# Moving attention groups between two matmul stages, with a reordered prologue and last chunk, in a two-layer fused kernel

## The diff under test

Groups: before, units 9 to 143 have one group behind every odd one. After, one group stands behind every unit from 13 to 31 and from 35 to 39, and none behind units 41 to 59, which are the later units of `kvr`; from 61 on all is as before. Ten groups of each of the seven chunks that carry them move. Beside that, the quantising of the second half moves from units 8 and 9 to 10 and 11, the first evacuation of `f2` is split so that its banks are freed ahead of that, `wo` runs seven of its eight steps ahead of its last wait, and `fr` waits a half later. The last chunk has an order of its own for its statistics, evacuations and mixes. In the prologue the weight loads begin once the first query weights have landed, the first heads of attention go before the second preparation, two casts leave, and the loads of chunk 1 go earlier.

```diff
 
-    more = {36: 1}
+    extra = {14, 16, 18, 20, 22, 24, 26, 28, 30, 36, 38}
+    spared = set(range(41, 60))
     steps = []
...
         lo = steps[-1].stop if steps else 0
-        now = (0 if u < 8 else u % 2) + more.get(u, 0)
+        now = int(u >= 8 and (u % 2 == 1 or u in extra) and u not in spared)
         steps.append(range(lo, min(NGRP, lo + now)))
...
     def stage_of(ld):
-        return {19: 0, 20: 1, 21: 3}.get(ld, ld % 5)
+        return {19: 0, 20: 1, 21: 2}.get(ld, ld % 5)
 
...
     HEAD_AT = {2: [0], 4: [1], 6: [2], 7: [3, 4], 8: [5, 6], 106: [7], 108: [8], 110: [9], 112: [10]}
-    QUANT_AT = {**{u: u for u in range(6)}, 8: 6, 9: 7}
+    QUANT_AT = {**{u: u for u in range(6)}, 10: 6, 11: 7}
+    QUANT_LAST = {8 + g: g for g in range(8)}
+    LAST = NCH - 1
     LN_AT = {6 + 2 * k: k for k in range(8)}
...
 
-    P_AT = {49: (0, 0), 55: (0, 1)}
+    P_AT = {51: (0, 0), 58: (0, 1)}
+    TOT_AT = {15: 0, 48: 1}
     F1_AT = {(0, 3): (1, 0), (2, 1): (1, 1)}
...
                 l1_tr(c, 0, u - 20)
-            if u == 34:
+            if u == (34 if c < LAST else 35):
                 for k in range(2):
...
                 at_tr(0, *P_AT[s])
-            if s in (13, 46):
-                m = s // 46
+            if s in TOT_AT:
+                m = TOT_AT[s]
                 ps = take_bank(("tot", m))
...
                     done["u", c, hf, t] = mark(i)
-                    if (hf, t) == (0, 2):
+                    if (hf, t) == (0, 2 if c < LAST else 1):
                         h_tr(c)
...
                         xn_tr(c + 1, XN_AT[hf, t])
+                    if (hf, t) == (1, 2) and c == LAST:
+                        f_bc(c)
                 freed[w] = n["m"]
-            f_bc(c)
+            if c < LAST:
+                f_bc(c)
             if c + 1 < NCH:
...
 
-            for q in range(2):
+            for q in range(2 if c < LAST else 3):
                 take_bank(("kvr", c, q))
...
             kvr(0, 256, 512)
-            take_bank(("kvr", c, 3))
-            kvr(3, 0, 512)
-            after(c, 37)
+            if c < LAST:
+                take_bank(("kvr", c, 3))
+                kvr(3, 0, 512)
+                after(c, 37)
             e.wait_ge(s_mix, 6 * c + 5)
             kvr(1, 256, 512)
-            wk.append(weights(KVR + 1))
-            take_bank(("kvr", c, 4))
-            kvr(4, 0, 512)
-            after(c, 38)
-            after(c, 39)
-            take_bank(("kvr", c, 2))
+            if c < LAST:
+                wk.append(weights(KVR + 1))
+                take_bank(("kvr", c, 4))
+                kvr(4, 0, 512)
+                after(c, 38)
+                after(c, 39)
+                take_bank(("kvr", c, 2))
             e.wait_ge(s_mix, 6 * c + 6)
-            kvr(2, 0, 512)
+            kvr(2, 0 if c < LAST else 256, 512)
+            if c == LAST:
+                take_bank(("kvr", c, 3))
+                kvr(3, 0, 512)
             freed[wk[0]] = n["m"]
+            if c == LAST:
+                wk.append(weights(KVR + 1))
+                take_bank(("kvr", c, 4))
+                kvr(4, 0, 512)
             for q in range(5, 24):
...
             w = [weights(WO), weights(WO + 1)]
-            for un in range(8):
-                p, hf, i = un // 4, (un // 2) % 2, un % 2
-                t = 2 * p + i
-                ps = take_bank(("wo", c, un))
-                if un == 0:
-                    e.wait_ge(s_rw, 8 * (c + 1))
-                for k in range(8):
+            def wo(un, ks):
+                hf, t = (un // 2) % 2, 2 * (un // 4) + un % 2
+                ps = Dps[bank["wo", c, un] % 4]
+                for k in ks:
                     ins = e.matmul(ps[:], rwT[:, k * 512 + t * 128:k * 512 + t * 128 + 128],
                                    ring[w[hf] % RING][:, k * 512:(k + 1) * 512],
-                                   start=(k == 0), stop=(k == 7))
-                done["wo", c, un] = mark(ins)
+                                   start=(k == 0), stop=(k == 7), skip_group_check=True)
+                return ins
+
+            for un in range(8):
+                hf = (un // 2) % 2
+                if un != 1:
+                    take_bank(("wo", c, un))
+                if un == 0:
+                    e.wait_ge(s_rw, 8 * c + 7)
+                    take_bank(("wo", c, 1))
+                    wo(0, range(7))
+                    wo(1, range(7))
+                    e.wait_ge(s_rw, 8 * (c + 1))
+                done["wo", c, un] = mark(wo(un, range(7 if un < 2 else 0, 8)))
                 if un in (5, 7):
...
                 ps = take_bank(("fr", c, un))
-                if un % 4 == 0:
-                    for q in range(2):
-                        k = bank["yh", c, p, q]
-                        e.wait_ge(s_bank[k % 4], k // 4 + 1)
                 for k in range(8):
+                    if un % 4 == 0 and k % 4 == 0:
+                        kb = bank["yh", c, p, k // 4]
+                        e.wait_ge(s_bank[kb % 4], kb // 4 + 1)
                     ins = e.matmul(ps[:], yn[:, k, 2 + t * 128:2 + t * 128 + 128],
...
 
+        e.wait_ge(s_wq[0], 16)
         for k in range(19):
...
                 oc = (u - 36) // 3 - 1
-                if 0 <= oc < 8:
+                if 0 < oc < 8:
                     inv(c, oc)
+            if u == 41:
+                inv(c, 0)
             for s in sched(c, u):
...
                 step(c + 1, s)
-            for q in [0, 3, 2] + list(range(5, 24)):
+            for q in ([0, 3, 2] if c < LAST else [0, 2, 3]) + list(range(5, 24)):
                 oc, m = q // 3, q % 3
...
 
-        def f2_evac(c, p, hf):
+        def f2_banks(c, p, hf):
 
...
                                        ALU.add).then_inc(s_bank[d], 1)
+
+        def f2_stats(c, p, hf):
+
             for i in range(2):
...
             mix(p, xk, CMK)
-            if p:
+            if p and c < LAST:
                 tern_evac(c, 0, 3)
...
         def after(c, u):
-            if u in QUANT_AT:
-                g = QUANT_AT[u]
+            quant = QUANT_AT if c < LAST else QUANT_LAST
+            if u == 7:
+                f2_banks(c, 0, 0)
+            if u in quant:
+                g = quant[u]
                 if g % 2 == 0:
...
                     s_evac(c + 1)
-            if u in (7, 15, 23, 31):
-                f2_evac(c, u // 16, u // 8 % 2)
+            if u == 8:
+                f2_stats(c, 0, 0)
+            if u in (15, 23, 31):
+                f2_banks(c, u // 16, u // 8 % 2)
+                f2_stats(c, u // 16, u // 8 % 2)
             if c == 0 and u in (30, 31):
...
                 mixes(c, 0)
-            if u == 34:
+            if u == (34 if c < LAST else 35):
                 for k in range(2):
...
         prep(0)
-        prep(1)
         for k in (0, 3, 1, 4, 2, 5, 6):
...
         xq16(0, 1)
+        prep(1)
         prep(2)
...
                             xn_evac(c + 1, t2)
-                    if (hf, t) == (0, 3):
+                    if (hf, t) == (0, 3 if c < LAST else 2):
                         h_stats(c)
+                    if (hf, t) == (1, 3) and c == LAST:
+                        f_evac(c)
                     d = d_wait(("u", c, hf, t))
...
                     e.tensor_tensor(xs, Dps[d][:], xs, ALU.add).then_inc(s_bank[d], 1)
-            f_evac(c)
+            if c < LAST:
+                f_evac(c)
             for g in range(8):
...
             for un in range(4):
-                if un < 3:
+                if un < 3 or c == LAST:
                     tern_evac(c, 0, un)
...
         bias_load(slot(8, 2), bsum, 0)
-        e.wait_ge(s_stg, 7)
-        cast(2)
         bias_x(0)
...
                 cast(1)
-
-        for c in range(NCH):
-            if c == 0:
+            if o == 12:
                 load(1, 0)
                 load(1, 1)
+
+        for c in range(NCH):
             for un in range(1, 32):
...
             if c == 1:
+                cast_at(("u", 1, 0, 3))
                 cast_at(("q", 2, 1))
+                cast_at(("q", 2, 5))
                 cast_at(("f2", 1, 0, 0))
...
```

## What the kernel has to compute

```python
x = L0_attn_x
xn = _layernorm(x, axis=-1)
x = x + _L0_attn_ref(xn, ...) + _L0_ffn_ref(xn, ...)
xn = _layernorm(x, axis=-1)
x = x + _L1_attn_ref(xn, ...) + _L1_ffn_ref(xn, ...)

def _L0_attn_ref(x, wq, bq, wu, bu):
    qh = (jnp.einsum('bse,oe->bso', x, wq) + bq).reshape(HEADS, b, s, hd)
    attn = jax.nn.softmax(jnp.einsum('hbqd,hbkd->hbqk', qh, qh) / math.sqrt(emb), axis=-1)
    out = jnp.einsum('hbqk,hbkd->hbqd', attn, qh).reshape(b, s, emb)
    return jnp.einsum('bse,oe->bso', out, wu) + bu

def _L0_ffn_ref(x, w1, b1, w2, b2):
    h = jax.nn.gelu(bitlinear(x, w1, b1), approximate=False)
    return bitlinear(h, w2, b2)          # int8 rows x ternary weights

def _L1_attn_ref(x, ...):
    k, v = mix(xn, xp, mix_k) @ Wk, mix(xn, xp, mix_v) @ Wv
    r = jax.nn.sigmoid(mix(xn, xp, mix_r) @ Wr)
    x = x + r * _wkv(k, v, time_decay, time_first) @ Wo
    kk = jnp.square(jax.nn.relu((0.5 * yn + 0.5 * yp) @ Wfk))
    return x + jax.nn.sigmoid(yn @ Wfr) * (kk @ Wfv)
```

## Baseline

| | |
|---|---|
| median of 3 runs | 3763.66 us (3763.4 to 3977.77) |
| profiled execution | 3758.32 us, its span 3756.8 us |
| spans of the cores | 3735.1 to 3756.8 us |
| PE busy | 3513.3 us (94%) |
| ACT busy | 2305.5 us (61%) |
| DVE busy | 2225.8 us (59%) |
| POOL busy | 1002.6 us (27%) |

### Profiler output for the unedited kernel

The page is one execution under the profiler, slowest core; times in us unless marked ns, Lnnn a source line. Parts: engine busy times, 40 slices in busy tenths (PEclk is TensorE's granted clock), DMA queues, the critical chain, the costliest instruction groups (busy, mean ns, idle before and its releaser), DMA issues.

```text
span 3756.8 us, 80306 instructions; the slowest of 8 cores (3735.1 to 3756.8 us)
## 1 busy us (share of the span) xinstructions
PE 3513.3 (94%) x26149; PEld 1742.1 (46%) x26492; DVE 2225.8 (59%) x3417; ACT 2305.5 (61%) x5481; POOL 1002.6 (27%) x1192
## 2 busy tenths in 40 slices
PE   6978899999999999999999999999999999998888
PEld 4434344454444544445444544445444454444443
DVE  6886565276654775366753866446753667537752
ACT  5964478465875478754785658754787547854130
POOL 1224121351214321341203512142203502034212
PEclk8569999999999999999999999999999999999999
DMA  7989766765646333452336333363335433362445
GB/s 231 269 206 181 154 134 129 220 180 169 148 141 224 109 134 124 160 190 102 135 119 208 130 130 119 127 217 113 130 125 172 177 111 121 130 211 87 148 150 202
DMA packets 98272, 588.29 MB, mean 157 GB/s; under 512 B 11088, under 2 KB 11088, under 8 KB 47952
## 3 DMA queue, kind: packets, MB, share of 16 engines
q1 hardware_dynamic: 76752, 478.25, 37.9%
q0 software_dynamic: 21120, 104.88, 13.2%
HBM read 610.34 MB, written 58.72 MB: 178 GB/s over the span
## 4 chain that ended last, share of the span: by engine, by line
PE 75%; DVE 10%; DMA 6%; issue 5%; ACT 2%; POOL 1%; DVEq 0%; ACTq 0%; SPq 0%; POOLq 0%
PE ps L670 12%; PE ps L687 11%; PE ps L518 11%; PE ps L555 10%; PE ps L335 6%; PE ps L318 6%; PE ps L590 4%; PE ps L533 3%; PE ps L638 3%; PE ps L375 3%; PE ps L657 2%; PE ps L301 2%; DMA xA<-wl 2%; DMA ring<-wc 1%; PE ps L574 1%
## 5 line engine op out<-in xcount | busy, mean ns | idle before, releaser
L754 ACT ACTIVATE E<-ps,mcols 128x512 bf16<-128x512 f32 x1792 | 1205.3, 684 | 413.8 <-PE ps L335 411.8
L555 PE MATMUL ps<-ring,H 128*128 128x512 fp8e4 x2048 | 478.7, 387 | 22.4 <-DVE xA L1179 11.1
L687 PE MATMUL ps<-ring,H 128*128 128x512 bf16 x1972 | 453.5, 381 | 11.6 <-DMA ring<-wb 7.7
L518 PE MATMUL ps<-xqT,ring 128*128 128x512 bf16 x2007 | 449.5, 382 | 12.8 <-DVE tmp L1121 5.4
L670 PE MATMUL ps<-H,ring 128*128 128x512 bf16 x1966 | 453.9, 379 | 4.3
L318 PE MATMUL ps<-qpk 64*128 64x512 bf16 x2048 | 391.8, 405 | 28.5 <-DVE V L1077 17.6
L754 ACT ACTIVATION_READ_ACCUMULATOR E<-ps,mcols 128x1 f32 x1792 | 363.1, 203 | 0.0
L1666 POOL TENSOR_TENSOR tmp<-tmp 128x512 f32<-128x512 f32 x248 | 315.7, 1273 | 127.7 <-ACT tmp L882 113.8
L1577 DVE TENSOR_TENSOR H<-tmp 128x512 bf16<-128x512 f32 x256 | 176.3, 689 | 284.7 <-ACT tmp L943 284.7
L335 PEld LDWEIGHTS ps<-V,E 128*128 128x128 bf16 x7168 | 234.7, 98 | 198.0 <-issue 196.4
L518 PEld LDWEIGHTS ps<-xqT,ring 128*128 128x128 fp8e4 x2048 | 200.5, 98 | 256.3 <-issue 22.3
(11 more groups left out here) (214 smaller groups left out, 4951.2 us busy)
## 6 DMA issues: line engine op xcount, KB each, us to landing
ring<-wb SPq DMA_DIRECT2D x314, 1024.0 KB, 5.4
ring<-w SPq DMA_DIRECT2D x192, 512.0 KB, 3.3
wb<-wc POOLq DMA_DIRECT2D x30, 1024.0 KB, 14.2
H<-wl SPq DMA_DIRECT2D x12, 2048.0 KB, 28.7
ring<-wc POOLq DMA_DIRECT2D x20, 1024.0 KB, 11.1
out<-xA POOLq DMA_DIRECT2D x32, 512.0 KB, 4.7
xA<-x POOLq DMA_DIRECT2D x28, 512.0 KB, 5.9
x<-wl SPq DMA_DIRECT2D x5, 2048.0 KB, 22.3
```

Source lines behind the costliest of these rows:

```text
L518: i = e.matmul(ps[:], ring8[w % RING][:, k * 512 + j * 128:k * 512 + j * 128 + 128], xqT[:, k * 512:(k + 1) * 512], start=(k == 0), stop=( ...
L555: ins = e.matmul(pss[i][:], hqT[p][:, fb * 256 + i * 128:fb * 256 + i * 128 + 128], ring8[w % RING][:, (fb % 8) * 512:(fb % 8) * 512 + 512 ...
L687: ins = e.matmul(pss[i][:], kkT[:, fb * 512 + t * 128:fb * 512 + t * 128 + 128], ring[w % RING][:, (fb % 8) * 512:(fb % 8) * 512 + 512], s ...
L754: e.activation(out=Eb[:, es + 512 * a:es + 512 * a + 512], in_=Sps[2 * (s % 2) + a][:], func=AF.Exp, scale=1.0 / 32.0, bias=mcols[:, 2 * p ...
```

## Timing with the edit

The edit cost 4.6% of the run time.

The changed kernel is slower: its time over that of the kernel before is 1.0463, 95% interval 1.0433 to 1.0493. The profiled execution took 3935.24 us, its span 3933.7 us.

A forecast was written before the change was run, and what follows sets the result against it. TensorE was taken to bound the kernel outside the prologue. From 3764 us, the groups add 146 (20.8 a chunk over seven), less 18 for V's wait, 17 for the prologue and 5 for the last chunk: 3870 us, range 3815 to 3925.

The forecast's parts named there:

- The dense stretch: Units 13 to 31, with a group behind each: 18 steps of 3.79 us take 68.2 us, 25.3 more than before.
- What kvr gives back: Later kvr units: ten groups taken away save 10.2 us, and one wait on a copy 2.1, per chunk.
- wait of 2.1 us: In kvr, the one wait on a copy of accumulated values: expected to go, saving 2.1 us per chunk.
- The group behind unit 38: The extra group directly ahead of that behind unit 39: costs about 3.8 us per chunk.
- 4 more for other work: Other ScalarE and VectorE work in units 13 to 31, above all copies behind a long mix: estimated 4 us per chunk.
- the earlier freeing of banks: With later quantising, it should take away the wait for V, 17.6 us in all, entered as 18.
- the prologue: Before the chunks' steady work: a gain the size of its last long wait, 17.0 us, as fewer bytes compete there.
- the last chunk: The last of the eight chunks: a gain of about 5 us.

## Review

### Why the forecast of a loss was right and its size wrong

The change is slower by 4.6% because of the moved attention groups alone. With only their places put back, the kernel took 0.9866 of the time before (0.9842 to 0.9889), so the groups cost about 225 us (0.0597 of 3763) and the rest of the change gains about 50. (The moved groups without the rest were not run.) By stage, in chunk 3 of the slowest core, the groups add 26.9 us to f2 (73.5 to 100.4), 4.6 to kvr (68.1 to 72.7) and 2.9 to wo (24.1 to 27.0). In the mean over chunks 1 to 6 and all cores it is 26.8, 4.3 and 1.5, 32.6 a chunk.

**The dense stretch: right.** The forecast read, from the one place in the kernel before where groups stand behind neighbouring units, that four exponentials, the last score matmul and the first value matmuls form a loop of 3.79 us, and that a single unit of f2 cannot hide it. It gave 68.2 us for units 13 to 31; they took 68.5, in steps of 3.80. With exponentials of half the columns the step fell to 2.94 us, f2 from 100.4 to 85.6 us, and the kernel from 3935 to 3830 us. So the loop is the cause there: at least 14.8 of the 26.9 us are TensorE waiting on it, and 9.2 are the nine groups' own matmuls. The Trainium skill, "Perfetto Trace Analysis", section "Identifying the Most-Contended Engine", says that matmul busy time is no good measure of how near TensorE is to its limit. The traces agree: with the same 26500 matmuls TensorE is 3528.6 us busy with the groups put back and 3625.1 in the changed kernel, so about 96 us that are no added work show as busy time. The score matmuls have 76 of them (388.4 to 464.8), though one still takes 0.40 us in the mean: back to back they overlap, and four take 0.60 us, which they do not when each waits by itself. Of the other 20, 14 are in wo, whose first matmuls met the low clock.

**What kvr gives back: wrong, and this is the miss.** The forecast took ten groups of 1.02 us and a wait of 2.1 us off kvr, 12.3 us a chunk, as if TensorE alone set its pace. The same new places were also run with kvr keeping its ten groups and the last ten of the order, in fk and fv, left out in their stead. Against that kernel, kvr without the ten is 6.0 us shorter (78.7 to 72.7) and wo 2.4 longer (24.6 to 27.0), 3.6 given back; in the mean over six chunks and all cores it is 4.9. So some 7.4 us of the 12.3 did not come, 52 over seven chunks, and that is most of the gap. In fk and fv ten groups were worth 10.7 us.

With groups in kvr, TensorE does set the pace: three units with 1.5 groups took 6.84 us in the mean with the groups put back. Without them another loop is slower than TensorE: VectorE's second scan, GpSimd's copies of the last columns (0.49 and 0.18 us), its addition for the sigmoid (1.48), VectorE's product (0.69) and its next scans. It takes 6.22 us for three units, for which TensorE has 5.2 us of work. TensorE does not fall into that turn at once. Its late kvr units still follow at 5.18 us for three; the lag is paid partly as waits in the first half of kvr and above all ahead of wo, whose first matmuls waited 3.28 us for VectorE and then, at a granted clock of 0.55, took 6.47 us and not 3.61. When the addition was put ahead of the copies, the turn fell to 5.31 us, kvr and wo lost 7.7 us in this chunk and 6.4 in the mean, and the kernel went from 1.0463 to 1.0321. With the groups in kvr the same edit took only 0.4 us off a middle chunk's kvr. The sign was there to be read in the last chunk of the kernel before, which has no groups. Its VectorE already turned every 6.22 us, and the lag came out as a wait of 5.97 us ahead of wo:

```profile
3569.47 0.69 DVE L1279 SCALAR_TENSOR_TENSOR tmp<-tmp 128x512 f32<-128x512 f32 x1 [1.78 <-POOL tmp L1752]
...
3575.69 0.69 DVE L1279 SCALAR_TENSOR_TENSOR tmp<-tmp 128x512 f32<-128x512 f32 x1 [1.78 <-POOL tmp L1752]
...
3591.20 16.54 PE L638 MATMUL ps<-ring,H 128*128 128x512 bf16 x63 [5.97 <-DVE H L1273]
```

**The group behind unit 38: right in kind, too small.** It was put at 3.8 us, with 4 more for other work, above all copies that stand behind long work on VectorE. With the ten groups left in kvr, the new places made kvr 10.6 us longer. The wait of 2.1 us that was to go moved here and grew: the value matmuls behind unit 38 waited 3.88 us for a copy that VectorE has behind its mix and two scans. In the 8 us behind it the granted clock was 0.50, its lower level of 1.2 GHz: 16 matmuls took 5.25 us, and 3.61 a little later. With the copy ahead of the scans the wait was 0.47 us and kvr 4.5 us shorter. The Trainium skill, "TensorE: Matmul & The Clock Gate", section "Part 1: The HAM clock gate", states that TensorE's default is the halved clock and that activity lifts it. The traces fit that: PEclk is 0.92 and 0.89 in the kvr and wo of the changed kernel, which have the long waits, and 1.00 in those of the kernel before. How the 10.6 us divide further was not isolated.

**The rest of the change: right in sum, not term by term.** The forecast gave 40 us for the earlier freeing of banks (18), the prologue (17) and the last chunk (5). Measured together it is about 50. In the mean over the cores the kernel with the groups put back is 14 us earlier at chunk 1's f2, gains 35 over the next six chunks and 7 behind them. The middle chunks gave twice what was put down for them: f2 is 73.5 us with no idle time, against 78.6, and the wait of the scores for V went from 17.6 us to 0.9. The prologue's term came near in size but not by its reason, which is luck: the long wait that it was sized by fell only from 17.0 to 11.7 us in the changed kernel, while f1 of chunk 0 began 21 us earlier, of which 7 were lost again within chunk 0. Which edit gave which part was not isolated.

**The sum.** 20.8 us a chunk were forecast for the groups and 32.6 measured in the mean; over seven chunks the difference is 83. The rest gained some 10 more than forecast. That leaves 73, and the gap between 3870 us and the changed kernel's 3938 (1.0463 of 3764) is 68.

### What to carry to other kernels

Work that fills one engine's idle time also hides the loops of the stage it stands in. Before such filler is taken away, read the period of that stage where it already runs without it (here the last chunk), since that, and not the busy engine's work, is what remains. Read it on the engines of the loop: TensorE's own row can still show its short turn, with the lag paid where the next stage begins. The loop through the double buffer had a fixed period here, 3.80 us, and standing its pieces closer than that only made TensorE wait; and a helper engine did better when what others wait for next came ahead of what they need only later.

### What the runs showed of the hardware beyond what was expected

A wait can cost more than its length, through the granted clock. In the 8 us behind the wait of 3.88 us the clock was 0.50, and 16 matmuls took 5.25 us and not 3.61; behind the 3.28 us wait ahead of wo the first 16 took 6.47 us. Removing 3.4 us of the first wait gave back 4.5 us of stage time. The length of the wait alone does not decide it. Behind a wait of 2.07 us in kvr of chunk 3, the next 16 matmuls took 3.61 us in the kernel before (core 1, granted clock 1.00), and 5.16 us in the kernel with the groups put back (core 0, granted clock 0.70).

A GpSimd copy of one column, 128x1, took 0.49 us and the one behind it 0.18: on a path that goes round in 6.22 us even such pieces count.

Moving GpSimd's addition ahead of the copies also made it run beside VectorE's work, and both became slower: the median of the addition went from 1.48 to 2.12 us, and that of VectorE's last product of the turn, 128x512, from 0.67 to 1.03 us.
